# FFN weights as exact float16 halves, made mostly on GpSimd, in row tiles for paired DMA transposes

## The chip, the cores and the metric

The kernel runs on all eight cores of one Trainium2 chip. Each core handles half the queries of one of four sequences, with its own copy of all weights; no core talks to another. The time is that of the slowest core, in microseconds (us).

## What is computed

```python
def reference(x, Wqkv, bqkv, Wo, bo, gate_up_packed, gate_up_scales, down_packed, down_scales):
    xn = _layernorm(x, axis=-1)                      # x: 4 x 1024 x 512
    q, k, v = split(xn @ Wqkv + bqkv)                # 16 heads of 32
    scores = einsum('bhid,bhjd->bhij', q, k) / sqrt(32) + alibi_causal_bias
    s = einsum('bhij,bhjd->bhid', softmax(scores), v) @ Wo + bo
    w_gu = _dequant_fp4(gate_up_packed, gate_up_scales, 128)    # 2816 x 512
    w_down = _dequant_fp4(down_packed, down_scales, 128)        # 512 x 1408
    gate, up = split(einsum('bsh,oh->bso', xn, w_gu))
    y = einsum('bsi,hi->bsh', silu(gate) * up, w_down)
    return x + s * silu(y / sqrt(mean(y * y) + 1e-6))
```

`_dequant_fp4` takes eight 4-bit codes from each 32-bit word, looks each up among 16 values (0, 0.5, 1, 1.5, 2, 3, 4, 6 and their negatives) and multiplies it by a float16 scale, one for each output row and 128 inputs.

## The kernel before

Precision comes from pairs: an operand is kept as a float16 `hi` and a float16 `lo` (the rest), and a product is three float16 matmuls, hi x hi, hi x lo and lo x hi, summed in PSUM (`products`, L672).

**Steps.** After a prologue (normalised tokens transposed, values, the first q and k), a loop runs over 64 steps, four for each of 16 heads, and two more for the tail. In a step TensorE computes the scores of two steps on (L735), transposes the exponentials of the step before (L748, 128 columns at a time through `pt`), multiplies those of two steps before by the values (L753), and runs a share of the "filling": FFN gate, up and down (`y`) products and the q and k of later head groups. `fill_plan` (L65) gives each step an equal budget of filling in units of one 512-column matmul. Each engine has its instruction stream written out by hand and runs it in order; semaphores join them. For the scores `masked_max(s)` on VectorE (L1051) reads PSUM and frees it for the scores of step s + 2; ScalarE takes the exponential (L871); after the transposes ScalarE makes the hi halves of the probabilities (L847) and VectorE the lo halves (L1009), both from PSUM.

**FFN weights.** They come in 35 units of up to 512 columns: six batches of gate and up (4, 4, 4, 4, 4 and 2 output tiles, each four units) and three batches of down (4, 4 and 3 units). For each batch VectorE turns packed words into 8-bit floats in two half decodings (`decode`, L1012, all operands in SBUF), at the steps in `bits_at`: 2, 4, 6, 8, 12, 14, 16, 18, 28, 30, 33, 35, 38, 40. The units follow at the steps in `dec_at`: 2 to 5, 8 to 15, 22 to 25, 29 to 32, 34 to 46; each batch of gate and up is due at least five steps before the gate product that reads it. For each unit:

- GpSimd, one step ahead: codes times scales into float32, into one of two places of `staged` (`dec_scaled`, L568, L577);
- ScalarE: the float16 hi half (`dec_to_hi`, L874, L881);
- VectorE: the lo half, `staged` minus hi (`dec_to_lo`, L1114, L1116), at the end of its step;
- SP, one step later: a DMA transpose of the unit's 128 x 1024 row tile into the weight tile (`turn_weights`, L499, L514; for the two-tile batch two transposes, L510).

A row tile is one of `ROWS` = 4 places in `x_region`, where the tokens lay. GpSimd waits for the lo half of the unit two before, ScalarE for the transpose of the unit four before.

**Queues around it.** All DMAs of the loop are issued by SP in order: transposes and, every fourth step, the eight small loads of a head's q and k (`load_heads`, L479). In the prologue SP issues the transposes of units 0 and 1, head 0's loads, units 2 and 3, head 1's loads. Head 0's q loads wait for the lo halves of the first two q and k products, its last two k loads for the third. GpSimd's queue in the prologue is: scales (L628), unit 0, 1, low half of q/k product 0 (`qk_to_lo`, L565), unit 2, product 1, unit 3, product 2. In the loop it also has the low halves of the FFN's hidden tiles (L602) and the head outputs (L590, L594). Later the load of the output projection's weights (`wo_in`, L535) overwrites part of `x_region`.

`w_to_lo` and `w_to_hi` split weights of q, k and of the projection at the steps of `SPLIT_AT`; groups 2 and 3 of q and k at steps 6 to 9, one VectorE operation of SBUF operands each, a step later. `lo`, `hi` products of an item wait for a free bank among two (`work`), that is, for the read of the item two before (L387).

Of the kernel before, what the change touches and what calls it, by code (L numbers as in the profile page):

```python
# [17 lines left out]
ALU = mybir.AluOpType  # L18
# [81 lines left out]
ROWS = 4  # L100
DN_LOAD = 12
SPLIT_FROM = 6
# [6 lines left out]
def gated_attention_ffn(nc, x, wqkv, colb_t, bv, wo, bo, gu_packed, gu_scales, dn_packed, dn_scales,  # L109
# [38 lines left out]
    for _, _, _, ng in batches:  # L148
# [6 lines left out]
                ("qk", 0), ("x", 6), ("x", 7), ("dec", 0), ("v", 4), ("dec", 1), ("qk", 1), ("dec", 2), ("qk", 2),  # L155
                ("v", 5), ("dec", 3), ("v", 6), ("v", 7)]
# [22 lines left out]
    for k in range(1, len(batches)):  # L179
        if k >= 2:  # L180

            bits_from[k] = max(bits_from[k - 1] + 4, dec_from[k - 2] + batches[k - 2][3], BITS_FROM)
            if k == GU_BATCHES:
                bits_from[k] = max(bits_from[k], bits_from[k - 1] + DN_LOAD)
        dec_from[k] = max(bits_from[k] + DEC_AFTER, dec_from[k - 1] + batches[k - 1][3], 1)
        if k >= GU_BATCHES:
            dec_from[k] = max(dec_from[k], ends["qk", 3 * GROUPS - 1] + 1)
            assert all(dec_from[k] + g < part_at["y", 0, batches[k][1] + g] for g in range(batches[k][3]))
        else:
            if k >= RING:  # L190
                dec_from[k] = max(dec_from[k], ends["up", 2 * (k - RING) + 1] + 1)
            assert dec_from[k] + batches[k][3] <= starts["gate", 2 * k], (k, dec_from, starts)
# [22 lines left out]
    LO_BY_DVE = [True for d in range(DECS)]  # L215
# [7 lines left out]
    with ExitStack() as ctx:  # L223
# [29 lines left out]
        staged = x_region[:, 2048:3072].rearrange("p (c n) -> p c n", c=2)  # L253
        dec_rows = [x_region[:, n * 512:(n + 1) * 512].bitcast(F16).rearrange("p (c n) -> p c n", c=2) for n in range(ROWS)]
# [20 lines left out]
        scales_f32 = sb("scales_f32", [P, scale_at[-1]], F32)  # L275
# [58 lines left out]
        codes = sem("codes")  # L334
        scales_done = sem("scales_done")
        dec_made = sem("dec_made")
        dec_hi = sem("dec_hi")
        dec_lo = [sem("dec_lo_pool"), sem("dec_lo_dve")]
        dec_turned = [sem(f"dec_turned{n}") for n in range(ROWS)]
# [59 lines left out]
        SPLIT_AT = {SPLIT_FROM + 2 * (g - 2) + t: [(g, t)] for g in range(2, GROUPS) for t in range(2)}  # L399
# [26 lines left out]
        def lo_made(d):  # L426

            return dec_lo[LO_BY_DVE[d]], sum(LO_BY_DVE[e] == LO_BY_DVE[d] for e in range(d + 1))

        def turned_count(d):  # L430

            return 16 * sum(1 + (dec_width(e) < 4 * P) for e in range(d % ROWS, d + 1, ROWS))

        def dec_blocks(d):
# [4 lines left out]
            made = code_bits[:, k % 2, 0:no * ng, :, :].bitcast(F8).rearrange("p (t g) q b -> p g t (q b)", g=ng)[:, g, :, 0:256:2]  # L439
            at = scale_at[k]  # L440
            scales = scales_f32[:, at:at + no * ng].rearrange("p (t g) -> p g t", g=ng)[:, g, :]
            return made, scales.unsqueeze(2).broadcast_to([P, no, P])
# [4 lines left out]
        def _(sp):  # L447
# [51 lines left out]
            def turn_weights(d):  # L499
# [7 lines left out]
                sp.wait_ge(*lo_made(d))  # L507
                if kind == "gu" and no < 4:
                    for c in range(2):
                        sp.dma_start_transpose(wgu_sb[:, k % RING, g, c, 0:no * P].rearrange("p (t f) -> p t f", f=P),  # L510
                                               dec_rows_of(d, c)).then_inc(dec_turned[d % ROWS], 16)
                    return
                turned = wgu_sb[:, k % RING, g, :, :] if kind == "gu" else wdn_sb[:, first + g, :, :]
                sp.dma_start_transpose(turned.rearrange("p c (t f) -> p (c t) f", f=P),  # L514
                                       dec_rows[d % ROWS].rearrange("p c n -> p (c n)")
                                       ).then_inc(dec_turned[d % ROWS], 16)

            turn_weights(0)
            turn_weights(1)
            load_heads(0)  # L520
            turn_weights(2)
            turn_weights(3)
            load_heads(1)
            for s in range(STEPS):
                if s % QT == 1 and s // QT + 2 < HEADS:
# [5 lines left out]
                    if h == HEADS - 2:  # L531

                        sp.wait_ge(dec_lo[0], LO_BY_DVE.count(False))
                        sp.wait_ge(dec_lo[1], LO_BY_DVE.count(True))
# [15 lines left out]
        def _(pool):  # L550
# [17 lines left out]
            def dec_scaled(d):  # L568

                pool.wait_ge(codes, batch_of[d] + 1)  # L570
                if d == 0:
                    pool.wait_ge(scales_done, 1)
                    pool.wait_ge(unit_full, unit["x", 5] + 1)
                if d >= 2:
                    pool.wait_ge(*lo_made(d - 2))
                made, scales = dec_blocks(d)
                nc.gpsimd.tensor_tensor(staged[:, d % 2, 0:dec_width(d)].rearrange("p (t n) -> p t n", n=P), made,  # L577
                                        scales, ALU.mult).then_inc(dec_made, 1)

            def dec_to_lo(d):  # L580
                pool.wait_ge(dec_hi, d + 1)
                nc.gpsimd.tensor_tensor(dec_rows_of(d, 1), staged[:, d % 2, 0:dec_width(d)], dec_rows_of(d, 0),
                                        ALU.subtract).then_inc(dec_lo[0], 1)
# [44 lines left out]
            nc.gpsimd.tensor_scalar(scales_f32[:, :], scales_in[:, :], DEC_SCALE, None, ALU.mult).then_inc(scales_done, 1)  # L628
            dec_scaled(0)
            dec_scaled(1)  # L630
# [634 lines left out]
```

## Time and profile before

| what | us |
|---|---|
| median of three runs (257.64 to 290.81) | 258.71 |
| the profiled execution | 257.43 |
| its span, first to last instruction, slowest core | 255.6 |
| TensorE busy in it | 239.0 (93%) |
| VectorE busy | 207.5 (81%) |
| ScalarE busy | 166.6 (65%) |
| GpSimd busy | 108.2 (42%) |

The span is that of core 2. In the profile PE is TensorE, PEld its weight load, DVE VectorE, ACT ScalarE, POOL GpSimd and SP the engine that issues DMAs. Matmuls are pipelined and their records overlap, so a high PE share can hide small holes. A row of the timeline gives the start, the length, engine, line, operation and tiles (out<-in); in brackets is how long the engine stood idle before it and what ended that.

### The profile page before, as it was taken

The numbers are of one execution on the slowest core, as the hardware profiler recorded it, in microseconds if no ns is written. First come the engines' busy times: TensorE is split into PE (matmuls) and PEld (weight loads), VectorE is DVE, ScalarE is ACT, GpSimd is POOL, SyncE is SP. The second block draws the span as 40 slices with busy tenths as digits, with TensorE's granted clock in tenths as the row PEclk, the third lists the DMA queues.
The fourth block names the chain that finished last, engine by engine and source line by source line (L and its number), as shares of the span: only waits on it lengthen the run. The fifth ranks groups of instructions, "written<-read, shape, count | busy, mean of one in ns | idle before, by whom it ended". The sixth has DMA issues, their size and how long they took to land.

```text
span 255.6 us, 5247 instructions; the slowest of 8 cores (253.1 to 255.6 us)
## 1 busy us (share of the span) xinstructions
PE 239.0 (93%) x1813; PEld 138.6 (54%) x1813; DVE 207.5 (81%) x448; ACT 166.6 (65%) x295; POOL 108.2 (42%) x122
## 2 busy tenths in 40 slices
PE   6889999599897988999999999999999999999993
PEld 2344444255563554566575655655666666666541
DVE  4669966658999999978989999999898668777245
ACT  2533565358897677867866896878676578678220
POOL 2016786105537362343540774626540340306683
PEclk9999999889999999999999999999999999999998
DMA  6998334426363636332463313574889320310004
GB/s 173 271 303 227 104 60 98 102 60 94 90 76 83 122 90 128 84 113 64 90 99 71 73 39 75 117 149 105 88 111 186 110 53 13 99 65 4 1 3 164
DMA packets 49803, 25.93 MB, mean 101 GB/s; under 512 B 38128, under 2 KB 44400, under 8 KB 49648
## 3 DMA queue, kind: packets, MB, share of 16 engines
q1 hardware_dynamic: 49776, 25.59, 45.8%
q8 instruction: 15, 0.25, 0.4%
q14 instruction: 12, 0.10, 0.1%
HBM read 9.58 MB, written 1.05 MB: 42 GB/s over the span
## 4 chain that ended last, share of the span: by engine, by line
PE 68%; DVE 16%; issue 6%; DMA 4%; ACT 3%; SPq 1%; DVEq 0%; ACTq 0%
PE work L677 40%; PE pt L669 12%; PE ops L764 5%; DVE pt_sb L1009 4%; PE longs L744 3%; DVE x_region L1116 3%; DMA h_region<-in_wqkv 3%; DVE scores_sb L1058 3%; PE longs L778 2%; PE shorts L744 2%; DMA wgu_sb<-x_region 1%; PE work L778 1%; PE shorts L778 1%; DVE code_bits L1040 1%; ACT tf L859 1%
## 5 line engine op out<-in xcount | busy, mean ns | idle before, releaser
L847 ACT ACTIVATE pt_sb<-pt 128x512 f16<-128x512 f32 (+1 forms) x96 | 46.9, 523 | 32.6 <-PE pt L669 32.2
L677 PE MATMUL work<-xT,wgu_sb 128*128 128x512 f16 x264 | 64.1, 384 | 2.7 <-DMA wgu_sb<-x_region 2.7
L1009 DVE SCALAR_TENSOR_TENSOR pt_sb<-pt,pt_sb 128x512 f16<-128x512 f32 (+1 forms) x96 | 54.6, 596 | 14.4 <-ACT pt_sb L847 14.1
L871 ACT ACTIVATE scores_sb<-scores_sb,mn 128x256 f32<-128x256 f32 (+1 forms) x64 | 53.1, 829 | 11.8 <-DVE mn L1058 11.4
L577 POOL TENSOR_TENSOR x_region<-code_bits,scales_f 128x512 f32<-128x512 fp8e5 (+1 forms) x35 | 36.6, 1052 | 28.5 <-DVE x_region L1116 25.1
L669 PE MATMUL pt<-ident,scores_sb 128*128 128x128 f32 x320 | 46.1, 274 | 0.9 <-DVE pt_sb L1009 0.6
L669 PEld LDWEIGHTS pt<-ident,scores_sb 128*128 128x128 f32 x320 | 37.1, 141 | 12.9 <-issue 5.3
L677 PEld LDWEIGHTS work<-xT,wgu_sb 128*128 128x128 f16 x264 | 24.2, 98 | 26.8 <-DVE vals L1074 3.1
L677 PE MATMUL work<-xT,wqkv_sb 128*128 128x512 f16 x144 | 34.2, 379 | 0.6 <-issue 0.6
L1058 DVE CUSTOM_DVE_ANT_0 scores_sb<-longs,dist 128x1024 f32<-128x1024 f32 (+1 forms) x32 | 34.6, 1082 | 0.0
L677 PE MATMUL work<-wqkv_sb,h_region 128*128 128x512 f16 x132 | 31.4, 379 | 0.0
L602 POOL TENSOR_TENSOR h_region<-th,h_region 128x512 f16<-128x512 f32 x11 | 13.0, 1183 | 43.2 <-ACT h_region L913 43.2
L764 PEld LDWEIGHTS ops<-vals,pt_sb 128*128 128x128 f16 x640 | 27.9, 97 | 4.6
L764 PE MATMUL ops<-vals,pt_sb 128*128 128x66 f16 x640 | 29.8, 193 | 0.0
L1116 DVE TENSOR_TENSOR x_region<-x_region 128x512 f16<-128x512 f32 (+1 forms) x35 | 27.6, 790 | 1.9 <-ACT x_region L881 1.9
L565 POOL TENSOR_TENSOR qk_nat<-tf,qk_nat 128x512 f16<-128x512 f32 x12 | 14.8, 1231 | 16.8 <-ACT qk_nat L866 16.8
L881 ACT CAST x_region<-x_region 128x512 f16<-128x512 f32 (+1 forms) x35 | 20.8, 594 | 0.9 <-POOL x_region L577 0.8
L677 PEld LDWEIGHTS work<-xT,wqkv_sb 128*128 128x128 f16 x144 | 13.3, 98 | 14.3 <-issue 0.8
L677 PE MATMUL work<-wqkv_sb,xT 128*128 128x512 f16 x84 | 18.9, 379 | 1.1 <-DVE xT L1007 1.1
L1058 DVE CUSTOM_DVE_ANT_0 scores_sb<-shorts,dist 128x256 f32<-128x256 f32 (+1 forms) x32 | 17.6, 548 | 2.9 <-PE shorts L744 2.9
L677 PEld LDWEIGHTS work<-wqkv_sb,h_region 128*128 128x128 f16 x132 | 12.0, 98 | 11.6
L744 PE MATMUL longs<-k,q 128*128 128x512 f16 x64 | 17.7, 359 | 0.3 <-DVE mn L1058 0.2
(79 smaller groups left out, 274.6 us busy)
## 6 DMA issues: line engine op xcount, KB each, us to landing
k<-qk_nat SPq DMA_DIRECT2D x64, 64.0 KB, 2.0
h_region<-in_wqkv SPq DMA_DIRECT2D x12, 256.0 KB, 8.4
q<-qk_nat SPq DMA_DIRECT2D x64, 32.0 KB, 1.8
x_region<-in_x SPq DMA_DIRECT2D x3, 512.0 KB, 9.4
x_region<-in_wo SPq DMA_DIRECT2D x1, 1024.0 KB, 7.4
x_region<-in_x SPq DMA_DIRECT2D x1, 1024.0 KB, 6.8
out<-x_region SPq DMA_DIRECT2D x4, 256.0 KB, 2.1
code_region<-in_gu_packed SPq DMA_DIRECT2D x1, 704.0 KB, 7.9
```

The costliest lines, as they stand in the source:

```text
L565: nc.gpsimd.tensor_tensor(qk_nat[:, buf, 1, cols], tf[:, i % 2, :], qk_nat[:, buf, 0, cols], ALU.subtract).then_inc(qk_lo, 1)
L577: nc.gpsimd.tensor_tensor(staged[:, d % 2, 0:dec_width(d)].rearrange("p (t n) -> p t n", n=P), made, scales, ALU.mult).then_inc(dec_made, 1)
L669: mm = nc.tensor.transpose(pt[u % 2][:, i * P:(i + 1) * P], source(i), ident[:, :])
L677: mm = nc.tensor.matmul(dst, *terms[i], start=(i == 0), stop=(i == n - 1))
L744: mm = nc.tensor.matmul(slots[s % 2][:, c:e], q4[:, h % 2, i * P:(i + 1) * P], k4[:, h % 2, c:e], start=True, stop=True)
L764: mm = nc.tensor.matmul(dst, pt_sb[:, place, c, b * P:(b + 1) * P], vals[:, t, h, :], start=(t == 0 and c == 0), stop=(t == 2 * i + 1 and ...
L847: nc.scalar.activation(dst, src, ACT.Copy, scale=scale).then_inc(unit_hi, 1)
L871: nc.scalar.activation(scores_of[n], scores_of[n], ACT.Exp, bias=mn[:, s % 4:s % 4 + 1], scale=-1.0).then_inc(exp_done, 1)
L881: nc.scalar.copy(dec_rows_of(d, 0), staged[:, d % 2, 0:dec_width(d)]).then_inc(dec_hi, 1)
L1009: nc.vector.scalar_tensor_tensor(out=dst, in0=src, scalar=scale, in1=hi, op0=ALU.mult, op1=ALU.subtract).then_inc(unit_lo, 1)
L1058: nc.vector.tensor_tensor_reduce(scores_of[n], slots[s % 2][:, 0:WIDTH[n]], dist[:, S - WIDTH[n]:S], -SLOPES[s // QT] / QK_SCALE ** 2, 3e3 ...
L1116: nc.vector.tensor_tensor(dec_rows_of(d, 1), staged[:, d % 2, 0:dec_width(d)], dec_rows_of(d, 0), ALU.subtract).then_inc(dec_lo[1], 1)
```

## The change

Each scale is cut in two: the float16 scale with its two lowest mantissa bits cleared, and the remainder. A code times either part is exact in float16, so the hi and the lo half of a unit are two independent products, with no rounding, cast or subtraction.

- `cut_scales` on VectorE clears the bits (packed as 32-bit words); three GpSimd operations make the two float32 scales of each.
- 33 units are made by GpSimd, one operation for both halves (`make_dec`); units 1 and 3 by ScalarE, 16 activations of 128 columns in all, eight a unit, with the scale as a per-partition operand. The lo halves' instruction on VectorE, the cast on ScalarE and `staged` are gone.
- GpSimd makes a unit first in its step, as before, one step ahead of `dec_at`, but now waits in `vector_quiet` until VectorE's splits and decoding of the step before are done.
- `ROWS` is 8. Two units lie side by side and one DMA transpose turns both, issued when the second is made (the odd last one alone; for the two-tile batch four transposes at once). SP issues both pairs of the prologue ahead of head 0's loads.
- In the prologue units 0 and 2 are GpSimd's, ahead of all three q/k low halves; ScalarE has unit 1 ahead of value tile 4's read and unit 3 behind it, ahead of the reads of q/k products 1 and 2.
- The splits of group 3 move from steps 8 and 9 to 20 and 21. Half decodings are now at steps 2, 4, 7, 9, 13, 15, 17, 19, 29, 31, 33, 35, 39, 41, the units at 2 to 5, 8 to 11, 13 to 16, 22 to 25, 29 to 32, 35 to 47.
- The load of the projection weights waits for the last transposes to have landed.

```diff
-ROWS = 4
+ROWS = 8
-SPLIT_FROM = 6
+SPLIT_FROM = {2: 6, 3: 20}
...
-                ("qk", 0), ("x", 6), ("x", 7), ("dec", 0), ("v", 4), ("dec", 1), ("qk", 1), ("dec", 2), ("qk", 2),
-                ("v", 5), ("dec", 3), ("v", 6), ("v", 7)]
+                ("qk", 0), ("x", 6), ("x", 7), ("dec", 0), ("dec", 1), ("v", 4), ("dec", 2), ("dec", 3), ("qk", 1),
+                ("qk", 2), ("v", 5), ("v", 6), ("v", 7)]
...
-            bits_from[k] = max(bits_from[k - 1] + 4, dec_from[k - 2] + batches[k - 2][3], BITS_FROM)
+            bits_from[k] = max(bits_from[k - 1] + 4, dec_from[k - 2] + batches[k - 2][3] + (k < 5), BITS_FROM)
...
-    LO_BY_DVE = [True for d in range(DECS)]
+    MAKERS = [("act", "act") if d in (1, 3) else ("pool", "pool") for d in range(DECS)]
...
+        def turned_at(d):
+
+            return d % 2 == 1 or d + 1 == DECS
...
+        def dec_free(engine, d):
+
+            engine.wait_ge(codes, batch_of[d] + 1)
+            engine.wait_ge(scales_done, 1)
+            if d >= ROWS:
+                engine.wait_ge(*dec_in(d - ROWS))
+            else:
+                engine.wait_ge(unit_full, unit["x", d] + 1)
...
-                sp.wait_ge(*lo_made(d))
+                if not turned_at(d):
+                    return
+                low = d - d % 2
+                wait_made(sp, d)
...
+                a, e = low - first_dec[k], g + 1
+                turned = wgu_sb[:, k % RING, a:e, :, :] if kind == "gu" else wdn_sb[:, first + a:first + e, :, :]
+                sp.dma_start_transpose(turned.rearrange("p g c (t f) -> p (g c t) f", f=P),
+                                       row_region[:, low % ROWS * 1024:(low % ROWS + e - a) * 1024]
+                                       ).then_inc(turned_in, 16)
+
+            for d in range(first_dec[1]):
+                turn_weights(d)
             load_heads(0)
-            turn_weights(2)
-            turn_weights(3)
             load_heads(1)
...
-                        sp.wait_ge(dec_lo[1], LO_BY_DVE.count(True))
+                        for d in range(DECS - ROWS // 2, DECS):
+                            sp.wait_ge(*dec_in(d))
                         sp.dma_start(wo_in, wo).then_inc(wo_loaded, 16)
...
+            def make_dec(d):
+                if "pool" not in MAKERS[d]:
+                    return
+                dec_free(pool, d)
+                no = dec_width(d) // P
+                c0 = MAKERS[d].index("pool")
+                n = 2 - c0
+                nc.gpsimd.tensor_tensor(
+                    dec_rows[d % ROWS][:, c0:2, 0:dec_width(d)].rearrange("p c (t n) -> p c t n", n=P),
+                    dec_codes(d).unsqueeze(1).broadcast_to([P, n, no, P]),
+                    dec_scales(d)[:, c0:2, :].unsqueeze(3).broadcast_to([P, n, no, P]),
+                    ALU.mult).then_inc(dec_made["pool"], 1)
+
+            def vector_quiet(s):
+
+                if s - 1 in SPLIT_AT:
+                    pool.wait_ge(split_lo, V_SPLITS + 4 + sum(len(v) for at, v in SPLIT_AT.items() if at < s))
+                if s in bits_at:
+                    k, half = bits_at[s]
+                    if half:
+                        pool.wait_ge(codes, k + 1)
+                    else:
+                        pool.wait_ge(bits, 5 * k + 3)
...
-            dec_scaled(0)
-            dec_scaled(1)
-            qk_to_lo(0)
-            dec_scaled(2)
-            qk_to_lo(1)
-            dec_scaled(3)
-            qk_to_lo(2)
...
+            for d in range(first_dec[1]):
+                make_dec(d)
+            for i in range(3):
+                qk_to_lo(i)
...
                 if s + 1 in dec_at:
-                    dec_scaled(dec_at[s + 1])
+                    if s:
+                        vector_quiet(s - 1)
+                    make_dec(dec_at[s + 1])
...
+            def make_dec(d):
+                if "act" not in MAKERS[d]:
+                    return
+                dec_free(act, d)
+                for c in range(2):
+                    if MAKERS[d][c] == "act":
+                        for n in range(dec_width(d) // P):
+                            mm = nc.scalar.activation(dec_rows_of(d, c)[:, n * P:(n + 1) * P], dec_codes(d)[:, n, :],
+                                                      ACT.Copy, scale=dec_scales(d)[:, c, n:n + 1])
+                mm.then_inc(dec_made["act"], 1)
...
-                    dve.wait_ge(dec_made, first_dec[k - 1])
+                    wait_made(dve, first_dec[k - 1] - 1)
...
-                if s in dec_at and LO_BY_DVE[dec_at[s]]:
-                    dec_to_lo(dec_at[s])
```

## Rows read from the trace of the kernel before

**Rows 1.** Stretch, length; busy us (instructions) of PE, PEld, DVE, ACT, POOL; PEclk, DMA, GB/s.
```profile
52.00:105.00 53.00, 48.33 (x396) 28.42 (x394) 49.70 (x107) 41.12 (x72) 22.32 (x23) 0.99 0.51 93
105.00:150.00 45.00, 44.99 (x390) 28.23 (x389) 40.27 (x91) 34.81 (x62) 19.98 (x24) 1.00 0.37 79
```

**Rows 2.** First score of a head, timeline of TensorE: start us, us, instruction [wait].
```profile
54.44 0.27 PE L744 MATMUL shorts<-k,q 128*128 128x256 f16 x1
...
79.75 0.27 PE L744 MATMUL shorts<-k,q 128*128 128x256 f16 x1 [1.58 <-DVE mn L1058]
...
105.22 0.27 PE L744 MATMUL shorts<-k,q 128*128 128x256 f16 x1
...
150.09 0.27 PE L744 MATMUL shorts<-k,q 128*128 128x256 f16 x1
...
162.51 0.27 PE L744 MATMUL shorts<-k,q 128*128 128x256 f16 x1
```

**Rows 3.** Groups by line and form: busy us, mean ns | idle before, releaser.
```profile
L577 POOL TENSOR_TENSOR x_region<-code_bits,scales_f 128x512 f32<-128x512 fp8e5 x31 | 33.9, 1097 | 28.5 <-DVE x_region L1116 25.1 <-DVE code_bits L1045 3.4
...
L881 ACT CAST x_region<-x_region 128x512 f16<-128x512 f32 x31 | 19.2, 619 | 0.8 <-POOL x_region L577 0.8
...
L871 ACT ACTIVATE scores_sb<-scores_sb,mn 128x256 f32<-128x256 f32 x16 | 8.1, 507 | 4.7 <-DVE mn L1058 4.6
```

**Rows 4.** Line 1116 alone: stretch, length, VectorE's busy us (instructions), PEclk, DMA.
```profile
52.00:105.00 53.00, 10.05 (x12) 0.99 0.51 93
105.00:185.00 80.00, 12.29 (x17) 1.00 0.45 89
```

**Rows 5.** Prologue, timeline: start us, us, engine, instruction [idle before it].
```profile
28.00 0.84 POOL L628 TENSOR_SCALAR scales_f<-scales_in 128x132 f32<-128x132 f16 x1
...
30.14 0.43 DVE L1045 TENSOR_SCALAR code_bits<-code_bits 128x512 uint32<-128x512 uint32 x1
...
35.00 0.78 ACT L859 ACTIVATE tf<-work,colb,col 128x512 f32<-128x512 f32 x1 [1.49 <-PE work L677]
...
36.51 1.16 POOL L565 TENSOR_TENSOR qk_nat<-tf,qk_nat 128x512 f16<-128x512 f32 x1 [1.19 <-ACT qk_nat L866]
...
37.91 2.51 SPq L489 DMA_DIRECT2D q<-qk_nat  x4
...
40.47 2.49 SPq L496 DMA_DIRECT2D k<-qk_nat  x4
...
45.16 0.27 PE L744 MATMUL shorts<-k,q 128*128 128x256 f16 x1
...
48.54 3.02 PE L677 MATMUL work<-xT,wgu_sb 128*128 128x512 f16 x8 [2.68 <-DMA wgu_sb<-x_region]
```

**Rows 6.** Busy time behind the wait for weights, columns as in rows 1.
```profile
48.50:51.40 2.90, 2.86 (x9) 1.12 (x10) 0.61 (x2) 1.16 (x2) 0.00 (x0) 0.61 0.31 77
```

**Rows 7.** A GpSimd product beside VectorE; then two lines' min/median/max ns.
```profile
89.69 1.05 POOL L577 TENSOR_TENSOR x_region<-code_bits,scales_f 128x512 f32<-128x512 fp8e5 x1
...
89.76 1.13 DVE L1032 TENSOR_SCALAR raised<-code_region 128x256 uint32<-128x256 uint32 x1
...
L1032 DVE TENSOR_SCALAR raised<-code_region x9: 220/283/1133, 28.4 to 166.1; 128x256 uint32<-128x256 uint32 x7, 128x128 uint32<-128x128 uint32 x1, 128x192 uint32<-128x192 uint32 x1
...
L1009 DVE SCALAR_TENSOR_TENSOR pt_sb<-pt,pt_sb x96: 407/680/694, 53.3 to 238.0; 128x512 f16<-128x512 f32 x64, 128x256 f16<-128x256 f32 x32
```

**Rows 8.** Weight transposes: issue's min/median/max ns; time to landing.
```profile
L514 SPq DMA_TRANSPOSE wgu_sb<-x_region x20: 1232/1283/1790, 33.3 to 132.3; - x20
...
DMA to landing us min/median/max: 2.3/3.1/5.0
```

**Rows 9.** Load of wo: issue and landing; its first reader's line.
```profile
L535 SPq DMA_DIRECT2D x_region<-in_wo x1: 529/529/529, 193.0 to 193.0; - x1
...
DMA to landing us min/median/max: 7.4/7.4/7.4
...
L840 ACT ACTIVATE wo_sb<-x_region x4: 619/634/637, 207.9 to 215.0; 128x512 f16<-128x512 f32 x4
```

## How the time should change

> **What bounds the kernel now.** I read the busy time by stretch first, then the times at which TensorE starts each head's first score, then the waits, and last the single instructions around the places where TensorE stood.
>
> By stretch [rows 1], VectorE is busy 49.70 of 53 us between 52 and 105 us (94%), and 40.27 of 45 us between 105 and 150 us (89%). TensorE's busy share is high in both, but its records overlap and hide small holes, so I measure its pace otherwise: each head is four steps with the same attention work and an equal budget of filling products, so the time from one head's first 256-column score to the next is a clock. From 105.22 to 150.09 four heads take 44.87 us, 11.22 each [rows 2]; there TensorE never waits. From 54.44 to 105.22 four heads take 50.78 us, which is 5.9 us more than 4 x 11.22, and in the middle of it the row at 79.75 says what TensorE waited for: 1.58 us for the masked maximum of VectorE. From 150.09 to 162.51 one head takes 12.42, 1.2 us more. So the loop loses 5.9 + 1.2 = 7.1 us while VectorE is nearly full, and nothing elsewhere. The other hole is in front of the loop: TensorE waits 2.68 us for the first gate's weights, until 48.54, and then runs 8 products in 3.02 us [rows 5], with a granted clock of 0.61 from 48.5 to 51.4 us [rows 6], so partly at 1.2 instead of 2.4 GHz.
>
> **What the change removes.** For each of 35 units VectorE loses one subtraction (L1116), ScalarE one cast (L881, 0.619) and GpSimd its product to float32 (L577, 1.097) [rows 3]. VectorE's subtractions cost 10.05 us (12 of them) between 52 and 105 us and 12.29 us (17) between 105 and 185 us [rows 4]. Two of the four weight splits that fell in the first stretch move from steps 8 and 9 to 20 and 21; they are operations of the same form and size as L1009 (median 0.680, [rows 7]), 1.36 us together. So VectorE's load in the first stretch goes from 49.70 to 49.70 - 10.05 - 1.36 = 38.3 us, against the 53 - 5.9 = 47.1 us that TensorE needs there. That leaves 8.8 us of slack, and between 105 and 150 us a load of 89% did not hold TensorE at all.
>
> **What it adds on GpSimd.** 33 units are now one product of 1,024 results, float16, where there were 512. The trace has no such form. From below, one 512-result product of 1.10; from above two of the float16 subtraction that GpSimd runs in 1.16 [rows 5], so 2.3. The work per result is that of L577, so I take two of its 1.05 at 89.69 [rows 7]: 2.1 us. In all 33 x 2.1 against today's 35 products is some 33 us more on an engine that is busy 22.32 of 53 us in the first stretch [rows 1]; there 12 units add about 12 us, so it keeps a third of the time free. What stands behind these longer products on its in-order queue are the low halves of q and k, of the FFN's hidden tiles and the head outputs. Each of these is read a step or more later, by ScalarE's next reuse of a buffer or by loads for the next head, so I cost them at nothing in the loop; without that cover each would cost about 1 us.
>
> **Contention.** An all-SBUF operation of VectorE is held by a GpSimd product under way: at 89.76 us a shift that has a median of 0.283 took 1.13, and it ended when the product begun at 89.69 did [rows 7]. Operations that read PSUM are not held: the 96 of L1009 stay at or under 0.694 [rows 7]. The change takes away the subtraction, which is of the kind that is held, doubles the product that holds, and makes GpSimd wait at a unit until VectorE's splits and decoding of the step before are done. A unit then runs beside the masked maximum, the probabilities' low halves and the banks' reads, all from PSUM. But the wait looks only at the step before. Where GpSimd is a step late, its product can meet the decoding of the step itself, as at 89.69. I count two such meetings of about 2.1 us, half of each reaching TensorE through the masked maximum: 2.0 us. The loop then returns 7.1 - 2.0 = 5.1 us; bounds are 7.1 (no meeting) and, if meetings are many, the rival below.
>
> The Trainium skill, "SBUF — State Buffer", section "SBUF: two separate sides", says that the pair of ports which VectorE and GpSimd share is locked for a whole instruction and the loser stands still; this trace agrees (1.13 us for 0.283). It speaks against a GpSimd product of twice the length, and is the mechanism of the second rival.
>
> **The prologue.** The scales now need a cut on VectorE and three small GpSimd operations in place of one that began at 28.00 and took 0.84 [rows 5]; with 3 x 0.84 after the cut they are ready at about 31.2, just behind the codes (30.14 + 0.43, [rows 5]). Units 0 and 2 go to GpSimd, 31.2 to 35.4. Units 1 and 3 are 8 ScalarE pieces of 128 columns each. No row has that form: below, a quarter of the 512-column cast of 0.619, so 0.155; above, the 256-column exponential with a per-partition operand, 0.507 [rows 3]. It is half way by size, so I take 0.33, or 2.6 us a unit. Queued on ScalarE between and behind them are the read of value tile 4 (0.6) and the reads of the first q and k products. Unit 1 ends at 33.9, the value read at 34.5, unit 3 at 37.1. So the read of the second qk product, at 35.00 today [rows 5], starts at 37.1 and ends with its cast (as today, 1.4 us after its start) at 38.5. GpSimd's low half of it (1.16, [rows 5]) ends at 39.7; and that is what SP's first q loads wait for. They start at 39.7, not 37.91; with 2.51 and 2.49 us of issues the k loads are out at 44.7, not 42.96. Head 0's score, at 45.16 today [rows 5], moves to about 46.9.
> On SP both pair transposes now stand ahead of these loads. Their issue takes 1.28 for one unit [rows 8]; two units cost between 1.28 and 2.56, and I take the larger. Pair 2/3 can go at 37.1 and is issued by 39.7, just as the q loads may start; even with the longest landing seen, 5.0 [rows 8], and as much again the weights are there before 47. So the wait for weights goes, but a later head load stands in its place: after two scores the first gate starts at 47.5, not 48.54: 1.0 us gained. If the shorter idle time (1.6 us instead of 2.7) leaves the clock at 2.4 GHz, the 8 products of 512 columns take 8 x 512 / 2.4 GHz = 1.7 instead of 3.02, 1.3 us more; the rows don't settle that, I take half, 0.6. The prologue gives 1.6 us. Bounds: with pieces of 0.155 the head loads are not late and all of it comes, 1.0 + 1.7 + 1.3 = 4.0; with 0.507 unit 3 ends 2.8 us later and the prologue loses 1.8.
>
> **Costed at nothing.** The projection weights' load now waits until the last transposes have landed, as row tiles lie in its place. It starts at 193.0 and lands 7.4 later; its first reader starts at 207.9 [rows 9], 7.5 us of cover. One step later and a landing of up to 5.0 use most of it; without cover it would cost up to 1 us. In the loop weights are made at least five steps ahead of their gate, so pairing, which holds a unit back by a step, costs nothing.
>
> **The sum**, against the profiled execution's 257.4 us: 257.4 - 1.6 - 5.1 = 250.7. The median of the runs is 258.7, 1.3 above; I leave the sum as it is.
>
> **Rivals.** First, the prologue loses and the loop gives only part: pieces at the upper end (-1.8) and, with three or four meetings instead of two, 3.5 us from the loop: 257.4 + 1.8 - 3.5 = 255.7. For it: nothing in the trace has ScalarE's short pieces, and head 0's loads have no cover. Against: the last q and k reads were already near the end of this stretch, so lateness in front of them is taken up in part by the value products that TensorE has before it needs head 0. Chance 0.14.
> Second, the longer product holds VectorE: GpSimd runs late, the guard looks at the wrong step, and units fall on decoding or splits. Each full meeting costs VectorE 2.1 us. The slack of 8.8 us is used up by 4 of the 12 units in the first stretch, and today's pace is back at (53 - 38.3)/2.1 = 7 of 12. At three of four units it is slower than before: 38.3 + 9 x 2.1 = 57.2, 4.2 over 53; and from 105 to 185, where the share of 105 to 150 us (40.27 of 45, [rows 1]) would give VectorE 71.6 of 80 us, 71.6 - 12.29 + 1.36 + 13 x 2.1 = 88.0, 8.0 over 80; in all 257.4 - 1.6 + 4.2 + 8.0 = 268.0. For it: the meeting at 89.69, behind a hidden tile's low half on GpSimd's queue. Against: most of a step VectorE reads PSUM, and there are only seven half decodings and two splits left in the first stretch to be met. Chance 0.10 for slower, 0.08 for five to seven meetings, which end near 256.
> Third, all meetings are avoided and the clock stays up: 257.4 - 7.1 - 4.0 = 246.3; the far end of the forecast, not a case of its own.
>
> **Chances.** Forecast 0.68, with a range of its own from 247 to 253.5; first rival 0.14, second 0.18. The range reaches from 246.3 to 256.5 and leaves out the slow end and a little at the fast one. A measurement of this kernel tells about 2% from no change (5.2 us of 258.7, so below 253.5 is faster): faster 0.68, within 2% 0.22, slower 0.10.
>
> **What would show it.** Heads at 11.2 to 11.5 us from 54 to 105 us, and no TensorE wait for the masked maximum, carry the loop's part; 12 or more there with VectorE's shifts and masks at 1 to 2 us means the second rival. 33 GpSimd products near 2.1 us, 16 ScalarE pieces near 0.33, the first score near 46.9, no wait for the first gate's weights and a granted clock of 1.00 at 48 to 51 us show the prologue's steps. The forecast is wrong if VectorE's load from 52 to 105 us stays above 47 us, or if the first score comes after 49.

## The result, and the profile after

| | before | after |
|---|---|---|
| median of four runs on one chip, us | 258.70 | 255.54 (254.89 to 255.73) |
| ratio to before, 95% interval | 1 | 0.9887 [0.9851, 0.9923] |
| profiled execution, us; its span | 257.43; 255.6 | 255.73; 253.9 (core 4) |
| start to head 0's first score | 45.16 | 46.61 |
| head 0's first score to head 1's | 9.28 | 5.07 |
| head 1's to head 15's first score ("the loop" below) | 164.15 | 165.09 |
| head 15's first score to the end | 37.0 | 37.1 |

One of the four runs before, 290.81 us, and one of five of e4_head0_between below, 281.53, fell in a slower state of the chip and are left out of the ratios.

The change gains 1.1%, where 3.1% was forecast (250.7 against 258.7). The lower rows say where: up to head 1's first score the new kernel is 2.76 us ahead (54.44 against 51.68), and over the 14 heads behind it it gives 0.94 back. The loop, which was to return 5.1 us, returned nothing. First the timeline of TensorE in the kernel after, head by head, which answers to [rows 2]:

```profile
46.61 0.28 PE L786 MATMUL shorts<-k,q 128*128 128x256 f16 x1 [0.18 <-DMA k<-qk_nat]
51.68 0.28 PE L786 MATMUL shorts<-k,q 128*128 128x256 f16 x1
62.62 0.27 PE L786 MATMUL shorts<-k,q 128*128 128x256 f16 x1 [0.24 <-DVE mn L1102]
74.60 0.27 PE L786 MATMUL shorts<-k,q 128*128 128x256 f16 x1
88.03 0.27 PE L786 MATMUL shorts<-k,q 128*128 128x256 f16 x1
101.32 0.27 PE L786 MATMUL shorts<-k,q 128*128 128x256 f16 x1
...
216.77 0.27 PE L786 MATMUL shorts<-k,q 128*128 128x256 f16 x1
```

The first of the four heads from 51.68 to 101.32 takes 10.94 us, then come 11.98, 13.43 and 13.29; 49.64 in all, against 50.78 before. Second, the busy time by stretch, which answers to [rows 1] and, in its last row, to [rows 6]:

```profile
52.00:105.00 53.00, 48.99 (x410) 29.78 (x409) 45.63 (x98) 36.59 (x62) 30.74 (x26) 1.00 0.43 85
105.00:150.00 45.00, 44.08 (x382) 27.42 (x381) 36.83 (x84) 31.95 (x56) 24.73 (x25) 1.00 0.43 92
47.00:51.00 4.00, 3.93 (x21) 1.78 (x20) 3.12 (x8) 2.27 (x5) 1.57 (x1) 1.00 0.33 82
```

VectorE fell from 49.70 to 45.63, not to 38.3, though its twelve subtractions and two splits are gone. Third, TensorE's waits by line and releaser (total us, times, longest):

```profile
PE longs L786 <- DVE mn L1102: 5.4, 6, 1.4
...
PE shorts L786 <- DVE mn L1102: 0.2, 1, 0.2
PE shorts L786 <- DMA k<-qk_nat: 0.2, 1, 0.2
```

The masked maximum held TensorE for 5.6 us; in the kernel before the same two rows of this view make 4.1. No wait for the first gate's weights is left. Fourth, the timeline of GpSimd, VectorE and TensorE around one of the six waits, with the instructions between left out:

```profile
73.78 1.16 POOL L640 TENSOR_TENSOR h_region<-th,h_region 128x512 f16<-128x512 f32 x1 [1.36 <-ACT h_region L957]
...
74.89 1.92 POOL L606 TENSOR_TENSOR x_region<-code_bits,scales_f 128x1024 f16<-128x1024 fp8e5 x1
74.91 2.05 DVE L1081 TENSOR_SCALAR code_bits<-code_region 128x256 uint32<-128x256 uint32 x1
...
78.02 0.94 DVE L1102 CUSTOM_DVE_ANT_0 scores_sb<-longs,dist 128x768 f32<-128x768 f32 x1
...
79.03 0.60 PE L786 MATMUL longs<-k,q 128*128 128x512 f16 x2 [1.43 <-DVE mn L1102]
```

GpSimd waited for ScalarE's cast of a hidden tile, made its low half (L640), and came to the unit only then. The product began at 74.89; VectorE's mask of a half decoding (L1081) began 0.02 us later and ended, 2.05 us long, just behind the product. The masked maximum stood behind the decoding on VectorE's queue, and TensorE behind that. The two lines' groups, with minimum, median and maximum in ns, show the mask free and held, and the longer product:

```profile
L1081 DVE TENSOR_SCALAR code_bits<-code_region x9: 223/856/2046, 30.2 to 170.8; 128x256 uint32<-128x256 uint32 x7, 128x128 uint32<-128x128 uint32 x1, 128x192 uint32<-128x192 uint32 x1
...
L606 POOL TENSOR_TENSOR x_region<-code_bits,scales_f x33: 1043/1911/2357, 31.8 to 185.9; 128x1024 f16<-128x1024 fp8e5 x29, 128x512 f16<-128x512 fp8e5 x4
```

In seven of the loop's fourteen half decodings an operation took over 1 us beside an instruction of GpSimd. Behind six of them (held at 74.91, 88.11, 94.63, 140.28, 163.61 and 170.83) stands one of the six waits of TensorE (1.43, 0.96, 0.81, 0.72, 0.48 and 1.02 us). Five of these were held by a unit's product; at 140.28 a low half of q and k came first and a product behind it. The seventh, at 68.66, was held 1.26 us by such a low half alone, and no wait stands behind it.

The kernel before had such holds too, more than the one of [rows 7]. Five of its fourteen half decodings have an operation of 1.08 to 1.27 us (at 89.76, 96.69, 102.95, 141.18 and 151.03), one beside a unit's product and four beside a low half of q and k or of a hidden tile, as here in its timeline. Two of TensorE's waits there (0.77 and 0.53 us, at 92.91 and 99.69) stand behind the first two:

```profile
96.45 1.16 POOL L565 TENSOR_TENSOR qk_nat<-tf,qk_nat 128x512 f16<-128x512 f32 x1
...
96.69 1.08 DVE L1037 TENSOR_SCALAR code_bits<-code_region 128x256 uint32<-128x256 uint32 x1
```

### The profile page after: what moved, and what is told of

Read it like the earlier page. It is cut to its first block, busy times and chain, and to the rows that moved or that the text cites. A ratio compares the mean times of both kernels' runs of the same rounds, so it can differ in the third digit from the quotient of the medians.

```text
span 253.9 us, 5175 instructions; the slowest of 8 cores (251.6 to 253.9 us)
## 1 busy us (share of the span) xinstructions
PE 238.9 (94%) x1813; PEld 139.4 (55%) x1813; DVE 191.9 (76%) x414; ACT 153.0 (60%) x276; POOL 129.4 (51%) x122
## 3 DMA queue, kind: packets, MB, share of 16 engines
HBM read 9.58 MB, written 1.05 MB: 42 GB/s over the span
## 4 chain that ended last, share of the span: by engine, by line
PE 73%; DVE 14%; issue 6%; ACT 5%; DMA 1%; DVEq 0%; ACTq 0%
PE work L719 41%; PE pt L711 13%; PE ops L806 6%; PE longs L786 4%; DVE scores_sb L1102 3%; DVE code_bits L1081 3%; PE longs L820 2%; ACT pt_sb L889 2%; PE shorts L786 2%; PE longs L837 2%; DMA x_region<-in_x 1%; DVE code_bits L1077 1%; DVE pt_sb L1053 1%; DVE code_bits L1084 1%; DVE raised L1076 1%
## 5 line engine op out<-in xcount | busy, mean ns | idle before, releaser
L606 POOL TENSOR_TENSOR x_region<-code_bits,scales_f 128x1024 f16<-128x1024 fp8e5 (+1 forms) x33 | 60.2, 1833 | 11.8 <-DVE code_bits L1084 9.0
L719 PE MATMUL work<-xT,wgu_sb 128*128 128x512 f16 x264 | 63.0, 379 | 0.1
L640 POOL TENSOR_TENSOR h_region<-th,h_region 128x512 f16<-128x512 f32 x11 | 12.8, 1160 | 39.5 <-ACT h_region L957 39.5
L596 POOL TENSOR_TENSOR qk_nat<-tf,qk_nat 128x512 f16<-128x512 f32 x12 | 14.1, 1173 | 15.3 <-ACT qk_nat L908 15.3
L628 POOL TENSOR_TENSOR xo<-ored,rsum 128x128 f32<-128x128 f32 x16 | 7.1, 445 | 18.3 <-DVE ored L1111 18.3
L719 PEld LDWEIGHTS work<-wqkv_sb,xT 128*128 128x128 f16 x84 | 8.1, 98 | 11.0 <-issue 1.3
## 6 DMA issues: line engine op xcount, KB each, us to landing
h_region<-in_wqkv SPq DMA_DIRECT2D x12, 256.0 KB, 7.9
out<-x_region SPq DMA_DIRECT2D x4, 256.0 KB, 2.1
```

The costliest lines, as they stand in the source:

```text
L596: nc.gpsimd.tensor_tensor(qk_nat[:, buf, 1, cols], tf[:, i % 2, :], qk_nat[:, buf, 0, cols], ALU.subtract).then_inc(qk_lo, 1)
L606: nc.gpsimd.tensor_tensor(dec_rows[d % ROWS][:, c0:2, 0:dec_width(d)].rearrange("p c (t n) -> p c t n", n=P), dec_codes(d).unsqueeze(1).br ...
L640: nc.gpsimd.tensor_tensor(hT[i][:, 1, :], th[:, i % 2, :], hT[i][:, 0, :], ALU.subtract).then_inc(h_lo, 1)
L719: mm = nc.tensor.matmul(dst, *terms[i], start=(i == 0), stop=(i == n - 1))
```

## Experiments

The theory: GpSimd's products meet VectorE's decodings because the guard looks one step back while GpSimd is a step late, and this eats what the loop was to return. Rivals: the product's total load on GpSimd, the splits' new place, ScalarE, or the order of SP's DMAs. All ratios are to the kernel before on the same chip (257.3 to 257.5 us on the chips of the experiments); the loop is that of the profiled execution. Line numbers shift by a few with each edit.

| kernel | ratio [95%] | median us | loop us | TensorE's waits for the masked maximum, us |
|---|---|---|---|---|
| before | 1 | 258.70 | 164.15 | 4.1 |
| after | 0.9887 [0.9851, 0.9923] | 255.54 | 165.09 | 5.6 |
| e1_guard_here | 0.9709 [0.9691, 0.9728] | 250.02 | 159.37 | 2.1 |
| e2_two_products | 0.9921 [0.9892, 0.9950] | 255.44 | 165.11 | 5.7 |
| e3_no_guard | 1.0090 [1.0061, 1.0118] | 259.63 | 169.38 | 7.9 |
| e4_head0_between | 1.0044 [1.0026, 1.0062] | 258.54 | 165.14 | 5.7 |
| e5_hi_by_scalar | 0.9848 [0.9805, 0.9890] | 253.77 | 162.41 | 2.5 |
| e6_hi_by_scalar_guard | 0.9696 [0.9660, 0.9732] | 249.73 | 159.98 | 1.3 |
| e7_quarter_products | 0.9628 [0.9576, 0.9681] | 247.66 | 157.91 | 0.2 |
| e8_splits_early | 0.9749 [0.9708, 0.9790] | 250.99 | 161.64 | 2.8 |
| e9_guard_all | 0.9671 [0.9644, 0.9697] | 248.64 | 158.51 | 1.3 |
| e10_guard_all_hi | 0.9668 [0.9649, 0.9686] | 248.81 | 159.22 | 1.1 |

### The guard on the right step, and none

```diff
                     if s:
                         vector_quiet(s - 1)
+                        vector_quiet(s)
```

> GpSimd waits ahead of a unit for VectorE's decoding and splits of the step before and of the step itself. Theory H (holding: in the changed kernel GpSimd is a step late behind hidden tiles' low halves, so the guard looks at the wrong step, and a 1.9 us product holds a decoding operation for up to 2.05 us, which delays the masked maximum): the operations of L1076, L1077 and L1081 fall back to about 0.3 us, TensorE's waits for the masked maximum fall from 5.4 us to under 1.5, the heads at 13.3 us fall to under 12, and the time falls by 4 to 6 us, to 250 to 251.5. Theory L (GpSimd's own lateness, or the place of decoding ahead of the next masked maximum, sets the loss): later units, no gain; 255 to 257.

```diff
-                    if s:
-                        vector_quiet(s - 1)
```

> The wait for VectorE ahead of a unit is gone, all else stays. Theory H: more meetings; each costs up to 2 us of VectorE and most of it reaches TensorE; 256 to 260. If the guard as it stands protects little, within 1 us of the changed kernel. Theory L: GpSimd is freed of waiting and the time falls, 253 to 255.

Waiting for the decoding of the step itself gives 0.9709 and a loop of 159.37 us, 5.7 less than the kernel after. Without any guard the loop takes 4.3 more, and the kernel is 0.9% slower than before. The waits of TensorE, with the guard at the step itself:

```profile
PE longs L787 <- DVE mn L1103: 1.9, 2, 1.1
```

And without a guard:

```profile
PE longs L784 <- DVE mn L1100: 7.9, 7, 2.1
```

So the guard is worth having, and as written it covers the wrong step. GpSimd's total load is not what sets the loss: with the guard at the step itself GpSimd is busier in the same stretch (the fifth engine; 33.35 us here, 30.74 in the kernel after), and TensorE is faster.

```profile
52.00:105.00 53.00, 50.56 (x435) 31.42 (x435) 44.14 (x100) 37.68 (x64) 33.35 (x27) 1.00 0.43 91
```

The time is as expected, but the waits are not all gone: 2.1 us are left, where under 1.5 was expected. One of the two shows in the timeline of e1_guard_here:

```profile
73.66 1.91 POOL L606 TENSOR_TENSOR x_region<-code_bits,scales_f 128x1024 f16<-128x1024 fp8e5 x1 [0.77 <-DVE wqkv_sb L1043]
...
74.70 1.01 DVE L1082 TENSOR_SCALAR code_bits<-code_region 128x256 uint32<-128x256 uint32 x1
...
75.53 1.21 POOL L640 TENSOR_TENSOR h_region<-th,h_region 128x512 f16<-128x512 f32 x1
75.75 1.26 DVE L1085 SCALAR_TENSOR_TENSOR code_bits<-code_region,code_bits 128x256 uint32<-128x256 uint32 x1
...
78.41 0.60 PE L787 MATMUL longs<-k,q 128*128 128x512 f16 x2 [1.06 <-DVE mn L1103]
```

The unit waited for a split, and began when the next decoding was about 1 us away. The hidden tile's low half behind it held the next operation too: that instruction is on no guard. The other wait, 0.85 us, stands behind an operation that a low half of q and k held (1.27 us at 93.38).

### Shorter products

```diff
-                nc.gpsimd.tensor_tensor(
...
+                for c in range(2):
+                    mm = nc.gpsimd.tensor_tensor(
+                        dec_rows_of(d, c).rearrange("p (t n) -> p t n", n=P), dec_codes(d),
+                        dec_scales(d)[:, c, :].unsqueeze(2).broadcast_to([P, no, P]), ALU.mult)
...
```

> Each GpSimd unit is two products of 512 results in place of one of 1,024. Theory H: VectorE gets the ports between the two, no hold is over about 1.1 us, the holds' sum falls by about half and so does TensorE's wait for the masked maximum (5.4 to about 2.7); time 252 to 254. Theory L: GpSimd has a little more to do (33 more instructions of fixed cost), time as the changed kernel's or up to 1 us over it.

```diff
                 no = dec_width(d) // P
+                no = no if d < ROWS else 1
...
-                    dec_rows[d % ROWS][:, c0:2, 0:dec_width(d)].rearrange("p c (t n) -> p c t n", n=P),
+                    dec_rows[d % ROWS][:, c0:2, 0:no * P].rearrange("p c (t n) -> p c t n", n=P),
...
```

> Leaves out three quarters of each GpSimd unit from unit 8 on (256 results of 1,024; the rest of the tile keeps older values), so that the product takes about 0.65 us; guard, waits and queues stay as in the changed kernel. Theory H: holds fall to a third, TensorE's wait for the masked maximum to about 1.5 us, heads 3 and 4 to under 12 us, time 250 to 251.5. If the loop's loss is not the holding but the order of VectorE's work or a later place of the units, it stays within 1 us of the changed kernel.

Two products of half the length bring nothing: the loop stays at 165.11. The timeline of e2_two_products, at the place shown above for the kernel after, says why:

```profile
74.58 2.10 POOL L605 TENSOR_TENSOR x_region<-code_bits,scales_f 128x512 f16<-128x512 fp8e5 x2
74.60 1.18 DVE L1079 TENSOR_SCALAR code_bits<-code_region 128x256 uint32<-128x256 uint32 x1
75.81 1.15 DVE L1082 SCALAR_TENSOR_TENSOR code_bits<-code_region,code_bits 128x256 uint32<-128x256 uint32 x1
...
78.44 0.61 PE L784 MATMUL longs<-k,q 128*128 128x512 f16 x2 [1.16 <-DVE mn L1100]
```

No operation is held longer than 1.18 us here, but after the first comes the second, held by the second product. 1.18 + 1.15 is 2.33 us, where the kernel after took 2.05 + 0.51 = 2.56 for the same two operations (the second from its timeline at 76.99). The expectation that halving would help missed.

The second kernel leaves out three quarters of each unit from unit 8 on; the guard, the instructions and their order stay. The loop takes 157.91 us, 6.2 less than before and 7.2 less than after. Its busy time by stretch:

```profile
52.00:105.00 53.00, 52.33 (x449) 32.13 (x448) 44.94 (x105) 38.78 (x68) 21.63 (x27) 1.00 0.51 97
```

and all of its waits for the masked maximum:

```profile
PE shorts L787 <- DVE mn L1103: 0.2, 1, 0.2
```

VectorE is busy 44.94 us here and 45.63 in the kernel after, nearly the same share; here TensorE loses 0.2 us to it, there 5.6. So the share does not tell the loss; the single held operation does. The kernel goes beyond what was expected (250 to 251.5 us, 1.5 us of waits), because meetings became fewer as well as shorter, with GpSimd busy 21.63 us: a quarter product meets a decoding at 73.99 and 135.39 alone, where no operation takes over 0.74 us and no wait follows. Of the two longer holds left in the loop, 0.86 us at 59.15 by a whole product and 1.27 at 67.73 by a low half of q and k, only the first has a wait behind it, that of 0.2 us.

### The order of the DMAs ahead of the loop

```diff
-            for d in range(first_dec[1]):
-                turn_weights(d)
+            turn_weights(0)
+            turn_weights(1)
             load_heads(0)
+            turn_weights(2)
+            turn_weights(3)
```

> Only SP's order in the prologue goes back: head 0's loads stand between the two pair transposes. If the prologue's gain of 2.8 us (first score of head 1 at 51.7 instead of 54.4) comes from weights that are there in time, the wait for the first gate's weights returns with 1.5 to 2.7 us, the clock falls behind it, and the time rises by 1.5 to 3 us, to 257 to 258.5. If it comes from VectorE's lighter prologue, the time stays within 0.7 us.

The kernel comes to 1.0044, the loop stays at 165.14. By the ratios the order is worth 1.0044 - 0.9887 = 1.6%, about 4 us, and by the profiled spans 2.5 (256.4 against 253.9): either way no less than the whole gain of the change (1.1%, or 1.7 us by the spans). The timeline of TensorE brings back the wait of [rows 5]:

```profile
44.93 0.28 PE L788 MATMUL shorts<-k,q 128*128 128x256 f16 x1
...
48.13 3.28 PE L721 MATMUL work<-xT,wgu_sb 128*128 128x512 f16 x8 [2.49 <-DMA wgu_sb<-x_region]
```

with the granted clock of that stretch (the column behind the five engines):

```profile
48.00:51.00 3.00, 2.87 (x8) 1.13 (x9) 0.00 (x0) 0.88 (x1) 0.00 (x0) 0.58 0.28 72
```

In this execution six cores have a mean granted clock of 0.993 over the whole span and take 256.0 to 256.4 us; two have 0.999 and take 254.4 and 255.4.

### Half of the work on ScalarE

```diff
-    MAKERS = [("act", "act") if d in (1, 3) else ("pool", "pool") for d in range(DECS)]
+    MAKERS = [("act", "act") if d in (1, 3) else (("act", "pool") if d >= 4 else ("pool", "pool")) for d in range(DECS)]
```

> From unit 4 on ScalarE makes the hi half (four pieces of 128 columns, about 1.22 us a unit) and GpSimd only the lo half (512 results, about 1.05); the guard stays as in the changed kernel. Theory H (what a meeting costs is the product's whole length): holds and GpSimd's work are both halved, unlike with two products in a row, so TensorE's wait for the masked maximum falls from 5.4 to about 2.5 us and the time to 252 to 254. Rival: ScalarE, with 1.22 us a unit on the way from scores to probabilities, gives it back: 255 to 257.

The same with the guard of e1_guard_here added:

> As the run with ScalarE's hi halves, and GpSimd also waits for VectorE's decoding and splits of the step itself. Theory H: the rest of the holds that the guard at the right step leaves (a 1.9 us product in a step in which VectorE reads PSUM for only 1.3 us) goes with the shorter product; 249 to 250.5, at or under the guard alone. If ScalarE's extra work costs: 251 to 253.

Making the hi halves on ScalarE halves every product in the loop, and without a better guard the loop is 2.7 us shorter than in the kernel after. The busy time of e5_hi_by_scalar by stretch shows the price, on the fourth engine:

```profile
52.00:105.00 53.00, 49.15 (x410) 29.89 (x411) 40.79 (x97) 49.31 (x110) 22.27 (x26) 1.00 0.44 86
```

ScalarE is at 49.31 of 53 us, and the loop is shorter all the same, so ScalarE is not what held the kernel after. With the guard it comes to 0.9696, which can't be told from e1_guard_here: once the meetings are guarded against, the shorter product is worth little.

### The splits' place, and a guard on more

```diff
-SPLIT_FROM = {2: 6, 3: 20}
+SPLIT_FROM = {2: 6, 3: 8}
...
+                        vector_quiet(s)
```

> The guard at both steps, and the splits of group 3 back at steps 8 and 9. By the forecast's working the move took 1.36 us of VectorE's work out of the stretch where it is fullest; with slack there after the change it is worth little: 250 to 250.8. If splits meet products or VectorE is still the bound up to 105 us, 251 to 252.

```diff
+                        vector_quiet(s)
                     make_dec(dec_at[s + 1])
...
+                    if kind != "y":
+                        vector_quiet(s + (kind == "up"))
```

> The guard at both steps, and GpSimd waits for VectorE's decoding and splits also ahead of the low halves of q and k and of the hidden tiles (1.16 us products of two SBUF operands). Theory H: the last holds of 1 to 1.3 us go; TensorE's wait for the masked maximum falls from 1.9 to under 1 us, time 248.5 to 249.8 against 250.0 with the guard on units alone. If these products, now later, hold ScalarE or the head loads up: 250 to 252.

The same on top of e6_hi_by_scalar_guard:

> The same wait ahead of all GpSimd products, with the hi halves of the loop's units on ScalarE and GpSimd products of 512 results. Theory H: 248 to 249.5, against 249.7 without the wait ahead of the other products; with ScalarE fuller by some 13 us in the first stretch than in the run above it may be no better than that one.

With the splits back at steps 8 and 9 the loop takes 161.64 us, 2.3 more than e1_guard_here; the ratios' intervals overlap a little, so their move is worth between nothing and some 2.5 us. It did not cause the loss. In this profile three splits are held themselves (1.12, 1.41 and 0.98 us at 70.80, 73.20 and 79.28, where a free one takes 0.68). Guarding the low halves of the hidden tiles and of q and k as well leaves 1.1 + 0.2 us of waits, where under 1 was expected. Its row:

```profile
PE longs L789 <- DVE mn L1105: 1.1, 2, 0.8
```

With e10_guard_all_hi it has the lowest ratios of the kernels that compute everything, 0.9671 and 0.9668. Both are about 2.2% below the kernel after by the ratios, 2.7% by the medians. What the second guard adds is not settled: the interval of e9_guard_all overlaps that of e1_guard_here, and that of e10_guard_all_hi that of e6_hi_by_scalar_guard, each pair differing by this guard alone.

## Why the prediction missed, step by step

**Where the loop loses** held. VectorE's masked maximum is what TensorE waits for, and with the meetings fewer and short (e7_quarter_products) the loop returns 6.2 us, near the 7.1 read from heads before.

**VectorE's load, 38.3 us,** was too low, and the use made of it was wrong. Of the 7.3 us between it and 45.63, about half is holding: the masks and shifts of L1081, L1076 and L1077 take 4.4 + 2.7 + 2.2 = 9.3 us in that stretch (11 operations), and the same 11 took 5.5 in the kernel before. The rest is mostly not from meetings: the window from 52 us begins nearer to head 1's first score and takes in more of the heads' work (the low halves of the probabilities take 14.95 us there instead of 13.61, the reads of the heads' outputs 2.3 instead of 1.7), and the sum took 10.05 us off a busy time in which records overlap. The criterion that the forecast is wrong above 47 us would have passed this result: the average slack of 8.8 us did not help, because VectorE runs in order and the held operation stands right ahead of the next masked maximum.

**Contention is the step that failed:** "I count two such meetings of about 2.1 us, half of each reaching TensorE". The size of one was right: the product takes 1.92 us (2.1 taken), and the six waits of TensorE average 0.9, near half. The number was wrong, six for two. The only meeting that its rows show is that at 89.69 [rows 7], a GpSimd product late behind a hidden tile's low half; the trace before had five half decodings held already, four of them by low halves, which the forecast costed at nothing. The change then adds some 8 us of GpSimd's busy time to the same stretch (22.32 to 30.74), and the low halves still wait for ScalarE; so a product came late to six of the fourteen half decodings, and a guard on the step before is then a guard on the wrong step. With the guard extended by one step and nothing else changed, the loop returns 164.15 - 159.37 = 4.8 of the forecast 5.1, with two waits of 1.9 us in all left, near the two meetings and 2.0 us that the forecast allowed for (though one of them is a low half's, which it had costed at nothing). The median is 250.0, where the forecast was 250.7; the prologue is better than forecast there too. That the meetings cause the loss is shown by two edits that change the guard alone: with none the loop takes 169.38, with the right one 159.37. Quarter products, with 157.91, agree, but they shorten the product and GpSimd's load together. Of these differences TensorE's wait rows carry 2.3 of 4.3, 3.5 of 5.7 and 5.4 of 7.2 us. TensorE's idle time in the loop (the loop less its busy time there) carries a little more: 6.8 us in the kernel after, 9.2 without a guard, 2.7 with the right one and 1.0 with quarter products. The rest lies in how its records overlap and was not traced.

The second rival named this mechanism, and its case of five to seven meetings, with a chance of 0.08, was to "end near 256". That time came, but in part by luck: the rival priced a meeting as load that uses up VectorE's slack, with seven of the first stretch's twelve units needed for the old pace, and three products met a decoding there for over 1 us. Its far end, 268.0 with three of four units held, is not reached even without a guard (259.6). The first rival's 255.7 is near by luck altogether: its prologue loses 1.8 us, where it gained 2.8, and its loop returns 3.5, where it returned nothing.

The rule of the Trainium skill, "SBUF — State Buffer", section "SBUF: two separate sides", that the shared ports are locked for a whole instruction, is borne out: 2.05 us for a mask whose form takes 0.29 at the median of L1076. The reads of PSUM stay free of it as forecast; the 96 probabilities' low halves of the kernel after stay at or under 0.693 us, as in [rows 7].

**The prologue** was undersized in the other direction. Its timeline in the kernel after:

```profile
31.82 3.78 POOL L606 TENSOR_TENSOR x_region<-code_bits,scales_f 128x1024 f16<-128x1024 fp8e5 x2
...
32.20 2.44 ACT L923 ACTIVATE x_region<-code_bits,scales_f 128x128 f16<-128x128 fp8e5 x8
...
40.07 2.52 SPq L516 DMA_DIRECT2D q<-qk_nat  x4
...
47.16 1.89 PE L719 MATMUL work<-xT,wgu_sb 128*128 128x512 f16 x8
```

Each step came within some 0.6 us: the first two products at 31.8 (31.2 forecast), pieces of 2.44 / 8 = 0.31 us (0.33), q loads at 40.1 (39.7), the first score at 46.61 (46.9), the first gate at 47.16 (47.5). The terms that were too small are the gate's gain, 1.4 us instead of 1.0, and the clock, of which half was taken: granted 1.00 from 47 to 51 us, the 8 products take 1.89 instead of 3.02, 1.1 us instead of 0.6. Together 2.5 instead of 1.6; by head 1's first score it is 2.76. e4_head0_between, where the wait for weights returns, has 0.58 and 3.28 us.

**Costed at nothing** held for the pairing and the projection weights: no wait of TensorE names a weight transpose or `wo`. The issue of a pair, bounded by 1.28 and 2.56 us, took 2.03 at the median of ten, and 3.13 at the longest:

```profile
L547 SPq DMA_TRANSPOSE wgu_sb<-x_region x10: 1805/2026/3130, 34.7 to 127.0; - x10
```

But GpSimd's low halves, also costed at nothing because they are read late, were not free: by running behind ScalarE they set when the products start, and they hold VectorE themselves (96.69 in the kernel before, 75.75 in e1_guard_here).

## What to carry to other kernels

When two engines hold each other up on shared ports, count which single operations can meet and what stands behind them on the in-order queue; slack in the average load did not protect this kernel. The trace before shows how many meetings there are already, if every operation of the kind is read and not only one. A wait that keeps two engines apart has to name the work that the late engine will really meet, so ask first whether that engine runs on the step that the wait assumes. And look at the order of the DMAs just ahead of a loop: here it was worth the whole 1.1% that the change gained as it was built.

## What was not expected of the hardware

Cutting a holding instruction in two lets one operation of VectorE through and then holds the next: 1.18 and 1.15 us behind two products of about 1.05 each (e2_two_products), for operations of 0.29 us (L1076, of the same form, at 54.87 us in the kernel after) and 0.43 (the median of L1084 there). Such holds one behind the other stand in its loop at 87.52, 93.84, 162.50 and 170.53 too (0.82 to 1.15 us each). So the total hold depends here on how many operations stand in a row, and not on the longest product alone.
